# Splitting the rows of the second half in every second unit of two head groups instead of every unit of one

**Profile.** One profiled execution on the slowest core, in us unless ns is written; L12 is line 12 of the kernel. 1 busy time (PEld: TensorE's weight loads), 2 busy tenths in 40 slices (PEclk: granted clock), 3 DMA queues, 4 the chain that ended last, 5 costly groups with the idle time before them and its releaser, 6 DMA issues.

```text
span 2417.2 us, 34196 instructions
## 1 busy us (share of the span) xinstructions
PE 2353.9 (97%) x11552; PEld 1975.7 (82%) x11552; DVE 1204.0 (50%) x2469; ACT 1108.1 (46%) x2516; POOL 1173.7 (49%) x918
## 2 busy tenths in 40 slices
PE   8999999889999999999999999989999999999999
PEld 6887877778888888888888888868887877878887
DVE  4762555555555555555555555536743233343532
ACT  3222123567676666666766666643332222322010
POOL 1411444456656655656665566555664344355110
PEclk9999999999999999999999999989999999999999
DMA  7676674543343344743343333368554455453111
GB/s 262 238 178 228 227 264 152 201 147 108 99 125 106 97 109 127 243 127 102 93 117 107 105 113 102 111 212 283 203 191 167 150 177 167 143 177 114 44 44 53
DMA packets 206875, 363.45 MB, mean 150 GB/s; under 512 B 18256, under 2 KB 127056, under 8 KB 206800
## 3 DMA queue, kind: packets, MB, share of 16 engines
q1 hardware_dynamic: 190416, 318.45, 42.0%
q10 hardware_dynamic: 15616, 41.95, 5.1%
q0 software_dynamic: 768, 2.10, 0.3%
HBM read 247.08 MB, written 115.36 MB: 150 GB/s over the span
## 4 chain that ended last, share of the span: by engine, by line
PE 78%; DVE 6%; DMA 6%; POOL 4%; ACT 3%; issue 2%; SPq 1%; ACTq 0%; DVEq 0%; POOLq 0%
PE ps L215 18%; PE ps L216 17%; PE ps L217 17%; PE ps L715 7%; PE ps L716 7%; PE ps L717 7%; PE ps L643 4%; DMA scores<-in_ctx 2%; DMA xc_scratch<-xring 1%; DMA wraw<-in_L_xattn_Wo 1%; DVE rows L1266 1%; POOL s_buf L1362 1%; POOL rope_tmp L1362 1%; ACT probs L893 1%; DMA xring<-in_x_tiles 1%
## 5 line engine op out<-in xcount | busy, mean ns | idle before, releaser
L215 PE MATMUL ps<-act_t,wq_t 128*128 128x512 f32 x1280 | 511.0, 399 | 3.5 <-DVE wq_t L1037 3.3
L216 PE MATMUL ps<-act_t,wq_t 128*128 128x512 f32 x1280 | 500.2, 391 | 0.0
L217 PE MATMUL ps<-act_t,wq_t 128*128 128x512 f32 x1280 | 500.2, 391 | 0.0
L1362 POOL TENSOR_TENSOR rope_tmp<-rope_tmp 128x512 f32<-128x512 f32 x144 | 192.2, 1335 | 364.6 <-DVE rope_tmp L1048 364.4
L715 PE MATMUL ps<-b_parts,a_parts 128*128 128x512 f32 x896 | 353.0, 394 | 11.2 <-POOL b_parts L1430 4.8
L716 PE MATMUL ps<-b_parts,a_parts 128*128 128x512 f32 x896 | 349.9, 391 | 0.0
L717 PE MATMUL ps<-b_parts,a_parts 128*128 128x512 f32 x896 | 349.8, 390 | 0.0
L1430 POOL TENSOR_TENSOR b_parts<-wraw,b_parts 128x512 fp32r<-128x512 f32 x112 | 195.0, 1742 | 274.8 <-ACT b_parts L924 274.8
L1207 DVE TENSOR_TENSOR a_parts<-xring,a_parts 128x1024 fp32r<-128x1024 f32 x112 | 147.8, 1320 | 350.9 <-ACT a_parts L919 350.9
L919 ACT ACTIVATE a_parts<-xring 128x1024 fp32r<-128x1024 f32 x112 | 118.8, 1060 | 417.0 <-PE ps L717 409.0
L215 PEld LDWEIGHTS ps<-act_t,wq_t 128*128 128x128 f32 x1280 | 241.7, 189 | 51.2 <-DVE wq_t L1037 3.7
(11 more groups left out here) (112 smaller groups left out, 4464.9 us busy)
## 6 DMA issues: line engine op xcount, KB each, us to landing
xring<-left_scratch SPq DMA_DIRECT2D x112, 512.0 KB, 3.5
left_scratch<-s_buf SPq DMA_DIRECT2D x64, 640.0 KB, 5.9
wraw<-in_L_xattn_Wq SPq DMA_DIRECT2D x64, 512.0 KB, 4.4
wraw<-in_L_xattn_Wo SPq DMA_DIRECT2D x64, 512.0 KB, 4.4
v_scratch<-kv_t ACTq DMA_DIRECT2D x32, 512.0 KB, 2.9
k_scratch<-kv_t ACTq DMA_DIRECT2D x32, 512.0 KB, 5.1
kv_t<-k_scratch SPq DMA_DIRECT2D x64, 256.0 KB, 5.0
kv_t<-v_scratch SPq DMA_DIRECT2D x64, 256.0 KB, 4.6
```

The lines of the kernel that those rows point to most:

```text
L215: eng.matmul(dst, lh, rh, start=(k == first), stop=False)
L216: eng.matmul(dst, lh, rl, start=False, stop=False)
L217: mm = eng.matmul(dst, ll, rh, start=False, stop=(k == last))
L1362: pool.tensor_tensor(tmp[:, 0, :], tmp[:, 0, :], tmp[:, 1, :], ALU.add).then_inc(done, 1)
```

**Timings so far.**

- time, median of 3: 2415.72 us (2412.52 to 2417.03)
- profiled execution, time / span: 2419.01 us / 2417.2 us
- PE busy: 2353.9 us (97%)
- ACT busy: 1108.1 us (46%)
- DVE busy: 1204.0 us (50%)
- POOL busy: 1173.7 us (49%)
- `rest_of_piece` (L1109), 8 of them: 1.23 us each, starts from 419.9 to 504.0 us
- 419.9 to 506.6 us: PE busy 74.10 of 86.70 us, granted clock 0.94
- 506.6 to 570.7 us: PE busy 60.37 of 64.10 us, granted clock 1.00

**Computes.**

```python
# x: (8, 256, 1024), context: (8, 256, 1024); H, KVH, D = 32, 8, 128
q = (layernorm(x) @ Wq).reshape(nb, q_len, H, D).transpose(0, 2, 1, 3)
k = (ctx @ Wk).reshape(nb, q_len, KVH, D).transpose(0, 2, 1, 3)
v = (ctx @ Wv).reshape(nb, q_len, KVH, D).transpose(0, 2, 1, 3)
q = q * cos + _rotate_half(q) * sin
k = k * cos + _rotate_half(k) * sin
scores = einsum('bhqd,bhkd->bhqk', q, k) / sqrt(D), masked
x1 = x + (softmax(scores) @ v) @ Wo
out = x1 + layernorm(x1) @ dequantize(qweight, qzeros, scales) + bias
```

**Change tried.** Pieces 0 to 3 are worked in group 0 and pieces 4 to 7 in group 1, which is now written out too, and its loop runs from group 2. In both, a piece is split behind the rest of an even unit, and stored in the odd unit that follows; the load of the next piece stands at the end of that odd unit in the queue of SyncE, behind the wait for the stores.

```diff
@@ sync
-            def attention(G, half, first=False, last=False, switch=False):
+            def attention(G, half, piece=None, last=False, switch=False):
...
-                    if first and u8 > 0:
-                        load_centred(u8)
+                    if piece is not None and u8 % 2 == 1 and piece + u8 // 2 < 7:
+                        load_centred(piece + u8 // 2 + 1)
...
-            attention(0, 0, first=True)
-            with sp.Fori(1, 7) as G:
+            attention(0, 0, piece=0)
+            attention(1, 0, piece=4)
+            with sp.Fori(2, 7) as G:
                 attention(G, 0)
@@ scalar
-            def attention(G, first=False, switch=False, last=False):
+            def attention(G, first=False, last=False, piece=None):
...
-                    if first and u8 > 0:
-                        store_parts(u8 - 1)
+                    if piece is not None and u8 % 2 == 1:
+                        store_parts(piece + u8 // 2)
...
-                    if first:
-                        split_piece(u8)
+                    if piece is not None and u8 % 2 == 0:
+                        split_piece(piece + u8 // 2)
...
-            attention(0, first=True)
-            store_parts(UPG - 1)
-            with act.Fori(1, 7) as G:
+            attention(0, first=True, piece=0)
+            attention(1, piece=4)
+            with act.Fori(2, 7) as G:
                 attention(G)
-            attention(7, switch=True)
+            attention(7)
@@ vector
-            def attention(G, half, first=False, switch=False, last=False):
+            def attention(G, half, switch=False, last=False, piece=None):
...
-                    if first:
-                        rest_of_piece(u8)
+                    if piece is not None and u8 % 2 == 0:
+                        rest_of_piece(piece + u8 // 2)
...
-            attention(0, 0, first=True)
-            with dve.Fori(1, 7) as G:
+            attention(0, 0, piece=0)
+            attention(1, 0, piece=4)
+            with dve.Fori(2, 7) as G:
                 attention(G, 0)
```

**After the run.** Change in run time: -0.48%.

The kernel after took 2404.52 us (median of 8 runs, 2401.68 to 2409.79), the kernel before beside it 2415.95 us (8 runs): a ratio of 0.9952, 95% interval 0.9940 to 0.9965, or 11.4 us less. The forecast was 2398 us in a range of 2393 to 2408 us.

What follows compares the result with a forecast made beforehand. The prediction took TensorE, busy 97% of the span, to bound the kernel. Of 23 us lost, 4 us for head-split pairs and 1.5 us of start-up stay: 17.5 us gained, 2398 us, range 2393 to 2408 us (8 in 10).

Steps and rivals of the forecast that it cites:

- Where the kernel is bound, and what is lost: TensorE, busy 97% of the span, loses 23 us in units with pieces: 17.3 us waiting, the rest mostly lowered clock.
- Why the pieces are late: At each unit's end VectorE waits 1.74 us for ScalarE's rounding and works 1.23 us, delaying the next rotation up to 3 us.
- The load waits: ScalarE's 4.4 us wait for a piece's load, and the 5.3 us TensorE stall mostly from it, should go fully.
- That the free unit catches the delay up: A piece-free unit behind each piece absorbs its 3 us delay; most pairs cost nothing, four with a weight-head split about 1 us.
- The sum: Of 23 us lost, 4 us and 1.5 us stay, so 17.5 us are gained, giving 2398 us.
- the term for what stays lost: Loss left in the stretch with pieces: 4 us for four pairs with a weight-head split, plus 1.5 us of start-up.
- The way to the other side: Pieces over two groups still lose 24 us, group 1's stores hindering its key loads: 2418 us; slower given chance 0.02.

**Why the prediction was right, and where it missed.**

The main cause of the gain of 11.4 us: in the units with pieces (a piece is 512 KB of the second half's rows, rounded by ScalarE, its rest then taken by VectorE) the loop of VectorE, ScalarE and GpSimd (rotation, its sum, rounding and exponents, and back to VectorE's next rotation) had become slower than TensorE, and the change gave it eight more units of TensorE time to do the same eight pieces, and ended the waits for late loads. In these stretches the loop needs 8.3 us a unit without a piece and 3.0 to 3.2 us more with one, TensorE 9.15 us a unit. With a piece in every unit 2.1 us are lost in each, 17.1 us in all, and 5.5 us of load waits come on top: 22.6 us, against 23.2 us lost by the trace of before. With a piece in every second unit 1.3 us are lost for each, 10.5 us by the loop and 11.1 us by the trace after. So of the 12.1 us that the traces differ by, 6.6 are the loop's and 5.5 the load waits'. With VectorE's rest moved to where it otherwise waits for ScalarE's exponents, TensorE lost nothing and the kernel took 2391.1 us, against 2404.6 us for the same kernel with the rest at the unit's end: so what a piece costs TensorE is VectorE's place for it, ahead of the next rotation.

- Where the kernel is bound, and what is lost. The prediction put the loss of before at 23 us, with 17.3 us of it as idle time of TensorE and the rest mostly as its lower clock. The 23 us held. The split of them did not tell the cause: when only the load was issued earlier, pieces in every unit, all of TensorE's stalls fell by 3.1 us, and the loss fell by 3.9 us, just what the load waits fell by. And in the stretch with pieces VectorE never waited for TensorE, and ScalarE's one wait for it (1.5 us) was followed by one of 2.6 us for the loop itself, so a slower TensorE did not slow the loop. The slower matmuls behind a long stall seem to have been paid out of time in which TensorE would have waited for the loop anyhow; no run kept the stalls and changed the clock alone, so that is argued and not shown.
- Why the pieces are late. The prediction named VectorE's 1.74 us of waiting and 1.23 us of work ahead of the next rotation (its first instructions for the next unit's queries), up to 3 us. That held: 3.0 us measured, 3.2 in units that split head weights.
- The load waits. The prediction expected ScalarE's 4.4 us wait for a load, and TensorE's 5.3 us stall behind it, to go fully. They went: no wait for a piece's load is left. What they were worth is their own 5.5 us (4.38 and 1.08), of which the run with the earlier load took 3.9 away and got 3.9 back in the trace of the stretch.
- That the free unit catches the delay up. This is the step that failed. The prediction estimated a slack of 1 to 3 us a unit and had most pairs cost nothing, with 1 us only for pairs with a head split in the odd unit, four in all, and 1 to 2 us of start-up: 5.5 us left. The slack is 0.9 us a unit (9.15 less 8.28), two units give 1.7 us back against a piece's 3.1, and every pair lost about 1.3 us, whichever of its units held the head split: 11.1 us left. With the pieces in every fourth unit, where four units give 3.5 us back, the loss fell to 1.6 us and the time to 2394.9 us. The slack is no constant either: in four units with no piece at all it is only about 0.3 us a unit, as in one of them GpSimd's sum waits behind its combine (9.85 us for that loop), a wait that a piece in the same unit hides. The slack could have been worked out from the trace of before: in the units with pieces the rotations lie 10.8 to 11.9 us apart, and less the piece's 3 us that leaves the loop's own 7.8 to 8.8 us. The prediction took it from the early units of 10.8 us alone, those without a head split.
- The sum. 17.5 us were forecast, 11.4 us measured. The direction and the range held; the term for what stays lost, 5.5 us, was half of the measured 11.1.
- The way to the other side was that a piece costs its 1.6 us or more though a free unit stands behind it, that GpSimd's combine (sums of the attention's output) pushes this to 3 us, and that eight over two groups lose 24 us, with group 1's stores in the way of its key loads. It was half true: each did keep a loss, but of 1.3 us. The combine added 0.2 us (pairs of 19.7 us with it and 19.5 without), and the trace after shows no wait for any load from 410 to 600 us. The stores issued by SyncE instead of ScalarE gave 2404.6 us, the same time.

**What to carry to other kernels.**

When side work is spread into a steady pipeline, find the loop of the supporting engines and its own time without waits; the slack of a unit is the main engine's step less that, and a piece of work needs as many units, its own counted, as its delay holds slacks. Measure that time in the units in which the work is to stand: waits that it hides there do not count. Better than spreading is to put the piece where its engine waits for another one in any case, here VectorE behind the masking: that cost TensorE nothing even in every second unit, though it slowed a sum of GpSimd's beside it. An idle gap of the main engine, with a slow clock behind it, is no price list: load waits of 3.9 us taken away gave 3.9 us, though the stall of 5.3 us and the slow clock behind it looked like more.

**What the runs showed of the hardware.**

TensorE's granted clock fell behind two of the long waits of before and not behind the short ones of after. Not every wait over 2 us was followed by a fall: behind one of 2.21 us (510.5 to 515.0 us before) the granted clock was 1.00. Windows of the trace before: behind a wait of 2.34 us, and behind one of 5.33 us (last columns: granted clock, DMA share, GB/s):

```profile
451.80:454.60 2.80, 2.80 (x8) 2.22 (x7) 1.41 (x2) 1.96 (x4) 0.31 (x1) 0.50 0.48 154
487.60:492.20 4.60, 4.60 (x17) 4.10 (x17) 2.56 (x4) 3.47 (x7) 2.78 (x5) 0.50 0.41 147
```

After, over the nine waits of 0.9 to 1.4 us:

```profile
416.10:564.20 148.10, 139.25 (x750) 118.86 (x750) 83.98 (x219) 100.34 (x256) 82.84 (x73) 1.00 0.57 177
```

A granted clock of 0.50 is the level of 1.2 GHz, 1.00 that of 2.4 GHz; at 0.50 matmuls of 512 columns followed each other every 0.43 us, at 1.00 every 0.23 us. The Trainium skill (TensorE: Matmul & The Clock Gate, "Wait — 56ns, not 53.3ns?") gives 426.7 ns cold and 215.7 ns warm from start to start of such matmuls: the first agrees with the trace, and the second lies a little under its 0.23 us.

VectorE's and GpSimd's instructions took longer beside each other. With VectorE's rest behind the masking, GpSimd's sum beside it took 2.28 us (489.92 us), where the sum's median in the kernel after is 1.29 us. In the kernel after, VectorE's rest took 1.42 us beside GpSimd's combine (496.70 us) and 1.23 us elsewhere.
